# A language-model tower's first mixture in three rounded-fp32 products, with its weights split by GpSimd during the first attention

## The diff under test

The first mixture's tiles get 256 rows, so there are 39 of them. Its products are made from rounded fp32 parts: each operand is a high part and a rest, and the three products high x high, rest x high and high x rest are summed in PSUM. ScalarE writes the high parts of the rows and evaluates Gelu twice, once in fp32 and once rounded; VectorE subtracts to get the rests. The parts of the weights are made by GpSimd during the first attention, in 64 pieces, and stored in DRAM; the experts load both parts, 2 MB for each of W1 and W2, on the sync engine's queue. In the first attention the mask matmul on the scores is gone: GpSimd sets the probabilities above the diagonal to zero after the exponential, and the product with the values waits for it. The steps at which the sums are folded, stored and spread are set by constants, and the normalization and the output product come one or two steps later.

```diff
-INVERT_AT, NORM_AT, OUT_AT = (4, 5), (6, 8), (7, 9)
+FOLD_AT, INVERT_AT, STORE_AT, SPREAD_AT = (2, 2), (4, 5), (5, 6), (6, 7)
+NORM_AT, OUT_AT = (8, 8), (8, 9)
...
-MOE0, MOE1 = Expert(8, 2, 1024, 2), Expert(32, 1, 64, 4)
+MOE0, MOE1 = Expert(8, 2, 1024, 2 * P, 2), Expert(32, 1, 64, P, 4)
+SPLIT, PIECE = MOE0.F * D // P, 512
+PIECES = SPLIT // PIECE
...
-                if causal and q0 == kt * P:
-                    mm = pe.matmul(bank[:, 0:P], t.ident_bf[:], maskT[:], start=False, stop=True,
-                                   skip_group_check=True)
...
-                pe.wait_ge(probs_ready, n + UNITS)
+                if causal and crossed(r, kt):
+                    pe.wait_ge(masked, masked_by[g, r, kt])
+                else:
+                    pe.wait_ge(probs_ready, n + UNITS)
...
+                def clear_above(n, kt):
+                    pool.wait_ge(probs_ready, n + 1)
+                    at = kt * P % 512
+                    cols = prob[:, n % PROB_SLOTS, at:at + P]
+                    pool.affine_select(out=cols, in_=cols, compare_op=ALU.is_ge, fill=0.0, base=0, pattern=[[1, P]],
+                                       channel_multiplier=-1).then_inc(masked, 1)
...
+                def load_piece(n):
+                    if n >= PIECES * NG:
+                        return
+                    g, k = n // PIECES, n % PIECES
+                    if g % 2 == 0:
+                        half = MOE0.F // PIECE
+                        src = a["L0_ffn_W1"][g // 2, k // half * P:(k // half + 1) * P,
+                                             k % half * PIECE:(k % half + 1) * PIECE]
+                    else:
+                        two = PIECE // D
+                        src = a["L0_ffn_W2"][g // 2, k * two * P:(k + 1) * two * P, :].rearrange("(c p) d -> p c d", p=P)
+                    dst = whole[:, n % 2, :]
+                    if g % 2:
+                        dst = dst.rearrange("p (c d) -> p c d", d=D)
+                    pool.dma_start(dst, src).then_inc(whole_in[n % 2], 16)
+                def split_piece(n):
+                    pool.wait_ge(whole_in[n % 2], 16 * (n // 2 + 1))
+                    if n >= 2:
+                        pool.wait_ge(parts_out[n % 2], 16 * (n // 2))
+                    high, rest = halved[:, n % 2, 0, :], halved[:, n % 2, 1, :]
+                    pool.tensor_copy(high, whole[:, n % 2, :]).then_inc(high_ready, 1)
+                    pool.wait_ge(high_ready, n + 1)
+                    pool.tensor_tensor(rest, whole[:, n % 2, :], high.bitcast(F32), ALU.subtract).then_inc(split, 1)
+                    pool.wait_ge(split, n + 1)
+                    g, k = n // PIECES, n % PIECES
+                    pool.dma_start(t.w_parts[g % 2][g // 2, :, :, k * PIECE:(k + 1) * PIECE], halved[:, n % 2].bitcast(F32)
+                                   ).then_inc(parts_out[n % 2], 16)
+                    load_piece(n + 2)
+                if causal:
+                    load_piece(0)
+                    load_piece(1)
+                for s, (g, r, kt) in enumerate(places):
+                    if crossed(r, kt):
+                        for u in range(UNITS):
+                            clear_above(s * UNITS + u, kt)
+                    elif causal:
+                        split_piece(g * PIECES + kt)
...
+        w1 = sb("w1", [P, NW, 2, DT, F], F32R)
+        w2 = sb("w2", [P, NW, 2, FT, D], F32R)
+        xr = sb("x_tile", [P, NX, SUB, XW])
+        target = sb("target_row", [P, NX, SUB], I32)
+        spare = sb("spare_row", [P, NT, SUB])
+        xT = [sb(f"xT_part{i}", [P, 2, DT, R], F32R) for i in range(2)]
+        hf = sb("hidden", [P, 2, FB, R])
+        hT = [sb(f"hidden_part{i}", [P, HR, FB, R], F32R) for i in range(2)]
...
+        PRODUCTS = ((0, 0), (0, 1), (1, 0))
...
+                def load_w(i):
+                    e = sp.value_load(t.table[0:1, 0, i:i + 1], min_val=0, max_val=E - 1)
+                    need = sp.value_load(t.table[0:1, 2, i:i + 1], min_val=0, max_val=1)
+                    if i >= NW:
+                        sp.wait_ge(hidden_full, NB * (i - NW + 1))
+                    sp.dma_start(w1[:, i % NW].bitcast(F32).rearrange("p l a f -> p (l a f)"),
+                                 t.w_parts[0][bass.ds(e, 1)].rearrange("o p l c -> p (o l c)"), cond=need
+                                 ).then_inc(w1_in[i % NW], 16)
+                    if i >= NW:
+                        sp.wait_ge(used, NB * (i - NW + 1))
+                    sp.dma_start(w2[:, i % NW].bitcast(F32).rearrange("p l a d -> p (l a d)"),
+                                 t.w_parts[1][bass.ds(e, 1)].rearrange("o p l c -> p (o l c)"), cond=need
+                                 ).then_inc(w2_in[i % NW], 16)
...
+                def up(n):
+                    i = n // NB
+                    if n % NB == 0:
+                        pe.wait_ge(w1_in[i % NW], 16 * (i // NW + 1))
+                        pe.wait_ge(xT_ready, i + 1)
+                    if n >= HR:
+                        pe.wait_ge(hidden_ready, n - HR + 1)
+                    for k in range(FB):
+                        ft = n % NB * FB + k
+                        for c, (wp, xp) in enumerate(PRODUCTS):
+                            for dt in range(DT):
+                                mm = pe.matmul(psH[:, n % HR, k * R:(k + 1) * R],
+                                               w1[:, i % NW, wp, dt, ft * P:(ft + 1) * P], xT[xp][:, i % 2, dt, :],
+                                               start=(c + dt == 0), stop=(c == 2 and dt == DT - 1))
+                    mm.then_inc(hidden_full, 1)
+                def down(n):
+                    i = n // NB
+                    if n % NB == 0:
+                        pe.wait_ge(w2_in[i % NW], 16 * (i // NW + 1))
+                        if i >= 2:
+                            pe.wait_ge(y_ready, i - 1)
+                    pe.wait_ge(low_ready, n + 1)
+                    for u in range(SUB):
+                        for k in range(FB):
+                            ft = n % NB * FB + k
+                            for c, (hp, wp) in enumerate(PRODUCTS):
+                                mm = pe.matmul(psY[:, i % 2, u * D:(u + 1) * D], hT[hp][:, n % HR, k, u * P:(u + 1) * P],
+                                               w2[:, i % NW, wp, ft, :], start=(u + ft + c == 0),
+                                               stop=(ft == FT - 1 and c == 2), skip_group_check=True)
+                    mm.then_inc(used, 1)
...
+                for n in range(NB * NT + LAG):
+                    if n < NB * NT:
+                        up(n)
+                    if n >= LAG:
+                        down(n - LAG)
+                    if n % NB == 1 and n // NB + 1 < NT:
+                        turn(n // NB + 1)
...
+                def high_x(i):
+                    act.wait_ge(turned, i + 1)
+                    if i >= 2:
+                        act.wait_ge(hidden_full, NB * (i - 1))
+                    act.activation(xT[0][:, i % 2], psX[:, i % 2, :].rearrange("p (a b) -> p a b", a=DT), ACT.Copy
+                                   ).then_inc(high_ready, 1)
...
+                    for k in range(FB):
+                        bias = x.b1[:, bass.ds(e * FT + n % NB * FB + k, 1)]
+                        for dst in (hf[:, n % 2, k, :], hT[0][:, n % HR, k, :]):
+                            op = act.activation(dst, psH[:, n % HR, k * R:(k + 1) * R], ACT.Gelu_apprx_tanh, bias=bias)
+                    op.then_inc(hidden_ready, 1)
...
+                def low_x(i):
+                    dve.wait_ge(high_ready, i + 1)
                     if i >= 2:
-                        dve.wait_ge(hidden_full, HBANKS * (i - 1))
-                    dve.tensor_copy(xT[:, i % 2], psX[:, i % 2, 0:DT * P].rearrange("p (a b) -> p a b", a=DT)
-                                    ).then_inc(xT_ready, 1)
+                        dve.wait_ge(hidden_full, NB * (i - 1))
+                    dve.tensor_tensor(xT[1][:, i % 2], psX[:, i % 2, :].rearrange("p (a b) -> p a b", a=DT),
+                                      xT[0][:, i % 2].bitcast(F32), ALU.subtract).then_inc(xT_ready, 1)
...
+                def low_hidden(n):
+                    dve.wait_ge(hidden_ready, n + 1)
+                    if n >= HR:
+                        dve.wait_ge(used, n - HR + 1)
+                    dve.tensor_tensor(hT[1][:, n % HR], hf[:, n % 2], hT[0][:, n % HR].bitcast(F32), ALU.subtract
+                                      ).then_inc(low_ready, 1)
```

More of the change, by code:

```diff
@@ L99, with __init__ @@
 class Expert:
-    def __init__(self, experts, top, hidden, slots):
+    def __init__(self, experts, top, hidden, rows, slots):
         self.E, self.top, self.F = experts, top, hidden
@@ L1101, in _ @@
+                fold_of(NG - 1)
+                store_of(NG - 1)
+                spread_of(NG - 1)
                 pool.wait_ge(spread, SPREAD * NG)
+                if causal:
+                    for i in range(2):
```

(46 more changed lines are left out.)

163 lines of the change are left out of this document (80 added, 83 removed).

## What the kernel has to compute

```python
h = tok(x)
h = h + attn0(layernorm(h))
h = h + ffn0(layernorm(h))
h = h + attn1(layernorm(h))
h = h + ffn1(layernorm(h))

def ffn0(x, Wg, bg, W1, b1, W2, b2):
    gate_scores = softmax(x @ Wg + bg, axis=-1)
    topk_scores, topk_idx = top_k(gate_scores, 2)
    topk_scores = topk_scores / (sum(topk_scores) + 1e-08)
    combine_w = einsum('bsk,bske->bse', topk_scores, one_hot(topk_idx, 8))
    for e in range(8):
        h = gelu(x @ W1[e] + b1[e])
        y = h @ W2[e] + b2[e]
        output = output + y * combine_w[..., e:e + 1]
    return output
```

## Baseline

| what | value |
|---|---|
| time, median of 3 | 3061.12 us (3060.01 to 3070.04) |
| profiled execution | 3065.63 us, its span 3063.9 us |
| TensorE matmul busy | 2494.0 us (81%) |
| VectorE, ScalarE, GpSimd busy | 1589.9, 1280.8, 480.2 us |
| 500 to 900 us (first attention), 400 us | TensorE 367.40, VectorE 247.36, ScalarE 227.94, GpSimd 34.70 us; DMA share 0.32, 54 GB/s |
| 1240 to 1340 us (experts), 100 us | TensorE 100.00, VectorE 12.83, ScalarE 30.97, GpSimd 12.72 us; DMA share 0.40, 132 GB/s |
| 1340 to 1500 us (experts), 160 us | TensorE 160.00, VectorE 20.16, ScalarE 50.29, GpSimd 21.93 us; DMA share 0.28, 90 GB/s |

### Profiler output for the unedited kernel

One profiled execution on the slowest core, in us unless ns is written; L12 is line 12 of the kernel. 1 busy time (PEld: TensorE's weight loads), 2 busy tenths in 40 slices (PEclk: granted clock), 3 DMA queues, 4 the chain that ended last, 5 costly groups with the idle time before them and its releaser, 6 DMA issues. The chain is left out here.

```text
span 3063.9 us, 48850 instructions
## 1 busy us (share of the span) xinstructions
PE 2494.0 (81%) x17539; PEld 1597.0 (52%) x17539; DVE 1589.9 (52%) x2943; ACT 1280.8 (42%) x2738; POOL 480.2 (16%) x550
## 2 busy tenths in 40 slices
PE   4674999999975189999983869999999999983375
PEld 2341444444434189999982515555555555543353
DVE  4586666666634211111116667677676776615533
ACT  0241655555551023333321616565565565650032
POOL 7351000000011711111110000000000000001443
PEclk6785999999995599999996959999999999995577
DMA  4245434433201322422313762232232232004255
GB/s 114 82 144 131 73 65 65 65 61 63 50 16 27 114 97 91 148 92 92 115 56 130 236 115 33 40 61 43 38 62 43 38 53 50 19 13 120 90 157 192
DMA packets 216135, 252.20 MB, mean 82 GB/s; under 512 B 38349, under 2 KB 166429, under 8 KB 215766
## 3 DMA queue, kind: packets, MB, share of 16 engines
q1 hardware_dynamic: 175126, 171.30, 25.3%
q0 software_dynamic: 19776, 44.22, 4.5%
q10 hardware_dynamic: 20992, 33.56, 3.3%
HBM read 276.12 MB, written 87.74 MB: 119 GB/s over the span
## 5 line engine op out<-in xcount | busy, mean ns | idle before, releaser
L1045 ACT ACTIVATE attn_prob<-attn_ps_scores_and_out 128x512 f32<-128x512 f32 (+3 forms) x1792 | 882.8, 555 | 710.5 <-PE attn_ps_scores_and_out L968 316.3
L777 DVE CUSTOM_DVE_ANT_0 attn_junk<-attn_ps_aux,all_bias_strip 128x1024 bf16<-128x1024 f32 x512 | 617.2, 1224 | 216.2 <-PE attn_ps_aux L755 211.3
L755 PE MATMUL attn_ps_aux<-attn_k_rows,attn_q_rows 96*128 96x512 bf16 (+3 forms) x1792 | 528.5, 377 | 110.3 <-DMA attn_k_rows<-qk_parts 68.5
L958 PE MATMUL attn_ps_scores_and_out<-attn_q_rows,attn_k_rows 122*128 122x512 bf16 (+4 forms) x1792 | 580.5, 363 | 12.6 <-ACT attn_prob L1045 8.3
L771 DVE TENSOR_REDUCE attn_mx<-attn_ps_aux 128x1 f32<-128x640 f32 (+6 forms) x352 | 354.3, 1026 | 130.9 <-PE attn_ps_aux L758 126.9
L968 PE MATMUL attn_ps_scores_and_out<-all_band,all_ident_r 128*128 128x192 f32 (+2 forms) x1280 | 340.8, 361 | 0.0
L755 PEld LDWEIGHTS attn_ps_aux<-attn_k_rows,attn_q_rows 96*128 96x128 bf16 x1792 | 133.0, 100 | 396.9 <-issue 118.3
L1487 ACT ACTIVATE experts_hidden<-experts_ps_hidden,kept_b 128x128 f32<-128x128 f32 x568 | 161.8, 368 | 347.2 <-PE experts_ps_hidden L1440 347.2
L968 PEld LDWEIGHTS attn_ps_scores_and_out<-all_band,all_ident_r 128*128 128x128 f32 x1280 | 245.4, 194 | 72.4 <-issue 1.3
L994 PE MATMUL attn_ps_scores_and_out<-attn_prob,attn_v 128*32 128x256 f32 x4096 | 274.5, 385 | 0.7 <-ACT attn_prob L1045 0.7
L1440 PEld LDWEIGHTS experts_ps_hidden<-experts_xT_tile,experts_w 128*128 128x128 f32 x2272 | 266.1, 193 | 7.6 <-DMA experts_w<-L_ffn_W 3.9
(11 more groups left out here) (237 smaller groups left out, 2565.9 us busy)
## 6 DMA issues: line engine op xcount, KB each, us to landing
experts_w<-L_ffn_W ACTq DMA_DIRECT2D x142, 1024.0 KB
qk_parts<-proj_part SPq DMA_DIRECT2D x192, 128.0 KB, 2.3
attn_q_rows<-qk_parts SPq DMA_DIRECT2D x192, 128.0 KB, 4.2
attn_k_rows<-qk_parts SPq DMA_DIRECT2D x192, 128.0 KB, 6.6
v_rows<-proj_v_stage SPq DMA_DIRECT2D x16, 1024.0 KB, 4.7
attn_v<-v_rows SPq DMA_DIRECT2D x32, 512.0 KB, 8.0
combine_y_rows<-y_rows SPq DMA_DIRECT2D x24, 512.0 KB, 7.8
experts_x_tile<-x_rows SPq DMA_DIRECT2D x71, 128.5 KB, 2.1
```

Of the source, the lines that this page charges most:

```text
L755: mm = pe.matmul(cols[:, h, k0:k1], qst[g % G][0:PROD, j + h, qt * P:(qt + 1) * P], kst[g % G][0:PROD, j + h, k0:k1], start=True, stop=True)
L777: dve.tensor_tensor_reduce(junk[:, n % 4, :], bank, t.bias_strip[:, at:at + S], 1.0, NEG, ALU.add, ALU.max, mx[:, g % 2, c:c + 1]).then_in ...
L958: mm = pe.matmul(bank, kst[g % G][0:KS, j, kt * P:(kt + 1) * P], qst[g % G][0:KS, j, q0:q1], start=True, stop=True)
L1045: act.activation(prob[:, n % PROB_SLOTS, at:512], psS[:, n % S_SLOTS, at:512], ACT.Exp).then_inc(probs_ready, 1)
```

## Forecast, written ahead of the run

TensorE was taken to set the pace in the first mixture's experts and be over 0.9 busy in the first attention; 72 - 15 + 15 = 72 us off 3061 gave 2989 us, range 2925 to 3060.

## On the chip

The edit cost 0.96% of the run time.

The changed kernel takes 3097.66 us (median, 3097.17 to 3098.14). Its ratio to the kernel before is 1.0096, with a 95% interval of 1.0068 to 1.0124: it is slower by 1.0%. The profiled execution took 3097.23 us, its span is 3095.5 us, 31.6 us more than the span before.

What follows compares the result with a forecast made beforehand.

Steps and rivals of the forecast that it cites:

- The step that failed: First attention: mask matmuls leave TensorE, values wait for GpSimd's selects, splits add 50 MB of traffic; net gain 15 us.
- milder, GpSimd could fall behind and stretch the attention: First attention: milder way to a slower kernel, no size given; slower as a whole had chance 0.13.
- The mask matmuls: First attention: 512 matmuls leave TensorE, covering 102.7 us overlapped, estimated at 25 us in the stream.
- The distance of rounded matmuls: Experts of the first mixture: each one-pass matmul of 256 columns with changing weights taken as 0.12 us.
- My rows for the 0.12 us: Profile before: second-attention rounded matmuls of 64 columns about 0.13 us apart; experts' fp32 loads every 117 ns.
- The gain of the experts: First mixture: TensorE's 551 us become 479 us, a gain of 72 us, less 15 us allowed for loads and pipeline.
- the 551 us of before: First mixture before: TensorE's three groups, 266.6, 257.0 and 27.4 us, taken together for 71 tiles of 128 rows.
- stayed below TensorE as forecast: Experts: ScalarE evaluates Gelu twice, 16 x 0.36 us plus a copy, about 6.4 us of a 12.3 us tile.
- The doubled weights: Experts: 4 MB per tile at an expert change takes some 12.7 us, about one tile; 15 us allowance includes such changes.

## Review

### Why the prediction was wrong

I forecast 2989 us and a gain of 72 us, 57 us of it from the first mixture and 15 us from the first attention; the kernel takes 3098 us and loses. The mixture stage won 46 us. The first attention lost 75 us, which is 90 of the 109 us by which the forecast is off.

The main cause is that GpSimd got two kinds of work for the same in-order queue, and other engines wait for what stands behind them. The selects set the probabilities above the diagonal to zero, and TensorE's product with the values waits for them. The splits make the two parts of the expert weights. In each group of heads, between the last select of step 4 and the first of step 9, GpSimd now has four splits of a copy (0.7 us), a subtraction (1.27 us) and two issued transfers (0.7 us each), and with them the store and the spread of the inverse sums: 17.0 us in all in one group. With the selects kept and the splits taken out the same two sets of selects lie 12.1 us apart; over the 16 groups the difference is 273 - 208 = 65 us. The store of the inverse sums is issued only behind two of the splits and the spread behind three, so the sums were there 16.7 us after the reciprocal where VectorE was ready for them after 11.6 us. It stood 5 us, and with it the row maxima, TensorE and ScalarE.

The stretch of the attention took 651.8 us before and 726.9 us with the change. With the mask matmul put back and the selects gone it took 654.6 us, with the selects kept and the splits gone 644.6 us. So the splits cost 3 us without the selects and 82 us with them; the 3 us is not clear of noise, the 82 us is. The whole kernel with the mask matmul back took 3028.41 us, 1.2% less than the kernel before (ratio 0.9877, interval 0.9857 to 0.9896).

The Trainium skill's page "TensorE: Matmul & The Clock Gate", section "Architectural detail: the array is 16× 32×32, not 1× 128×128", says that ScalarE and VectorE take their instructions strictly first in, first out, and so does each of GpSimd's processors ("per-Q7 strict FIFO"); the trace agrees, since the store of the sums was issued 6.5 us after the reciprocal, behind two splits, where it took 0.65 us before.

Point by point:

- **The step that failed** was "In return values wait for GpSimd's selects, and its 64 splits add 50 MB of traffic. I take a net gain of 15 us." I priced the splits as bytes and never as time in GpSimd's queue. Bytes were not the main cost: with all of the splits and their transfers, but with the mask matmul in place of the selects, the stretch took 654.6 us, and with all of the transfers and only the copy and the subtraction left out it took 665.2 us. In place of 15 us won the runs showed 75 us lost. One run speaks for a cost of transfers in another form: with the selects kept, the splits left out and four stores of 512 KB at a time issued by the sync engine the stretch took 693.5 us. I had named the true way only as "milder, GpSimd could fall behind and stretch the attention", without a time. GpSimd's share of busy time, 28% of the span, gives no warning either; 17 us of work between two sets of selects, where there are 12 us, do.
- **Order or amount.** With the sums ahead of the splits, the same work in another order, the kernel took 3081.24 us. VectorE's wait for the spread fell from 91.4 to 26.6 us, and TensorE's product with the values waited 131.5 us for the selects instead of 48.5. The stretch got 21 us shorter and was still 54 us longer than before. So it is mainly the amount of work between the selects, and the order for the most part chooses who waits.
- **The mask matmuls.** I took 25 us for them and 10 us back for the selects and the splits. With the splits taken out, the selects in place of the matmuls, with the later normalization, are worth 651.8 - 644.6 = 7 us, which is not clear of noise. In that run TensorE waits 36.3 us for selects, and 29.2 us instead of 11.7 us for the normalization, since the output product moved into the same step as the normalization. Whether the matmuls by themselves are worth 25 us no run shows.
- **The distance of rounded matmuls** was right: 0.12 us forecast, 118 ns measured. With half of the columns in five of six products with W1, twelve of them still took 1.35 us, 112 ns each. So the columns do not set it. That the load of the weights does is what is left, also because bf16 pairs of load and matmul come every 60 ns; no run changed the load itself. My rows for the 0.12 us were a pair of rounded matmuls and the fp32 loads of before, so it was a reading and not luck.
- **The gain of the experts** was right in kind and a little too large: 72 - 15 = 57 us forecast, 533.1 - 487.1 = 46 us measured. The mis-sized term is the 551 us of before, a sum of groups whose busy times overlap; the whole stage took only 533.1 us. In the trace before 690 matmul records came in 100 us, 50 to a tile, which is 7.25 us a tile and 515 us for 71 tiles. The stage after has 39 x 11.8 = 460 us of tiles, where I had 479 us, so the term for after was a little too large as well: four transposes took about 0.47 us and not 0.76 us.
- **ScalarE** stayed below TensorE as forecast, at 58 of 100 us, though one Gelu of 256 columns took 0.48 us. I had put in 0.36 us, the time of one with 128 columns.
- **The doubled weights** stayed off the path except at the start: TensorE's matmuls waited 5.9 us for them in the whole stage, at a DMA share of 0.62 and 232 GB/s.
- **The clock.** The granted clock from 300 to 900 us fell from 0.98 to 0.91 of full speed. In the group of the times above, TensorE stood still when the clock went to the lower of its two levels, 1.2 GHz, and it was still at that level when TensorE was at work again (windows view of the changed kernel: window, length, busy us of TensorE's matmuls, weight loads, VectorE, ScalarE and GpSimd, granted clock, DMA share, GB/s):

```profile
542.00:543.00 1.00, 0.00 (x0) 0.00 (x0) 0.00 (x0) 0.00 (x0) 0.70 (x3) 1.00 0.42 66
543.00:544.00 1.00, 0.00 (x0) 0.00 (x0) 0.01 (x1) 0.00 (x0) 1.00 (x4) 0.59 0.37 143
...
548.00:549.00 1.00, 1.00 (x8) 0.22 (x9) 0.92 (x1) 0.60 (x2) 0.05 (x1) 0.50 0.00 0
...
551.00:552.00 1.00, 0.64 (x7) 0.28 (x4) 0.73 (x1) 0.57 (x2) 0.01 (x1) 1.00 0.00 0
```

  Added up over windows of 1 us through the whole stretch, TensorE worked at the lower level for 49 us before and for 109 us with the change (59 us with the mask matmul back). If that work took twice its time, up to 30 of the 75 us are the clock's; this is an upper estimate. In this group the stall came first, so the lower clock made its loss larger and did not start it.

The Trainium skill's page "TensorE: Matmul & The Clock Gate", section "LDWEIGHTS (loading the stationary operand)", gives a load of 128 columns as 128 / 1.2 = 107 ns whatever the depth. The measured 112 to 121 ns between fp32 matmuls that each change their weights lie a little above it, and the bf16 ones, 60 ns apart, far below, so here the measured distances decide.

### What to carry to other kernels

Before work is given to an engine that seems idle, write down what stands in its in-order queue between two instructions that others wait for, and compare the sum with the time that passes between the two without the added work. Here that was 17 us against 12 us, at a busy share of 28%. Two changes that each cost nothing clear of noise on such an engine cost 75 us together, so measure them one at a time. And take the gain of a stage from the distance of its instructions or from its first and last start, not from a sum of overlapping busy times.

### What the runs showed of the hardware

- A rounded-fp32 matmul with 128x128 weights that change each time starts 112 ns after the last with 128 columns (ten of twelve) and 118 to 121 ns with 256; bf16 ones of 128 columns started 60 ns apart. Half the columns thus save under a tenth of the time of a matmul.
- On GpSimd a copy of 128x512 fp32 to rounded fp32 took about 0.69 us, a subtraction of the same size 1.27 us, a select of 128x128 about 0.33 us, and the issue of a transfer of 256 or 512 KB 0.71 to 0.76 us.
- Stores of four times 512 KB at once from the sync engine went with a wait of 3.9 us for a transfer of 16 KB issued by GpSimd, against 1.5 us without them. The same stores issued by GpSimd one at a time left the attention 28 us shorter (665.2 against 693.5 us), though they came with the loads as well.
